# Modulation on transposed rows in the first stage of a four-stage transformer kernel

**Profiler page.** How to read it: one execution, slowest core, us unless ns; L and a number is a source line. 1 busy time by engine, 2 the same in 40 slices (tenths; PEclk the granted TensorE clock), 3 DMA queues, 4 the chain that set the end, 5 groups by cost and what they waited for, 6 DMA issues and landing times. The chain is left out here.

```text
span 4748.1 us, 102193 instructions
## 1 busy us (share of the span) xinstructions
PE 4441.4 (94%) x34800; PEld 3260.0 (69%) x34800; DVE 2779.3 (59%) x7276; ACT 2660.4 (56%) x3791; POOL 1958.8 (41%) x1813
## 2 busy tenths in 40 slices
PE   6886999999999999999999998899999996899998
PEld 5674888888888888888888886555555553444443
DVE  5763777777777777777777775322122223644443
ACT  2333888888888888888888886211111110221221
POOL 2322666666666666666666665100000001222220
PEclk9887999999999999999999998899999998999999
DMA  5778877777777877777877774311010003000000
GB/s 165 215 224 272 284 245 260 246 261 249 257 257 249 262 243 262 245 262 244 262 246 259 247 259 161 95 27 27 18 27 22 22 9 138 18 27 18 27 18 18
DMA packets 273154, 788.57 MB, mean 166 GB/s; under 512 B 85488, under 2 KB 135152, under 8 KB 198512
## 3 DMA queue, kind: packets, MB, share of 16 engines
q1 hardware_dynamic: 248976, 756.61, 48.2%
q10 hardware_dynamic: 23904, 27.66, 2.0%
HBM read 695.72 MB, written 88.47 MB: 165 GB/s over the span
## 5 line engine op out<-in xcount | busy, mean ns | idle before, releaser
L631 POOL TENSOR_TENSOR b_low<-b_probs 128x512 f16<-128x512 f32 x1536 | 1581.3, 1040 | 937.4 <-ACT b_probs L713 924.9
L640 DVE CUSTOM_DVE_ANT_0 b_scores<-b_s_bank,b_scores 128x512 f32<-128x512 f32 x2048 | 1410.2, 689 | 588.2 <-PE b_s_bank L803 512.2
L713 ACT ACTIVATE b_probs<-b_t_bank 128x512 f32<-128x512 f32 x2048 | 1213.6, 593 | 319.7 <-PE b_t_bank L797 319.6
L706 ACT ACTIVATE b_scores<-b_scores,b_shift 128x1024 f32<-128x1024 f32 x1024 | 1168.6, 1141 | 19.4 <-DVE b_lifted L645 19.4
L795 PE MATMUL b_s_bank<-b_kst,b_qst 128*128 128x512 f32 x2046 | 988.7, 483 | 23.5 <-DMA b_mask<-mask 12.1
L797 PE MATMUL b_t_bank<-b_ident,b_scores 128*128 128x128 f32 x6144 | 1003.1, 272 | 0.0
L797 PEld LDWEIGHTS b_t_bank<-b_ident,b_scores 128*128 128x128 f32 x6144 | 798.0, 140 | 143.7 <-issue 0.5
L783 PE MATMUL b_o_bank<-b_vh,b_probs 128*128 128x99 bf16 x8192 | 890.7, 208 | 1.3 <-POOL b_low L631 1.3
L784 PE MATMUL b_o_bank<-b_vh,b_low 128*128 128x66 bf16 x8192 | 862.5, 193 | 0.0
L803 PE MATMUL b_s_bank<-b_mask,b_mask_diag 128*128 128x512 fp8e4 x2046 | 779.4, 381 | 0.0
L783 PEld LDWEIGHTS b_o_bank<-b_vh,b_probs 128*128 128x128 bf16 x8192 | 711.9, 97 | 1.7 <-POOL b_low L631 1.7
(11 more groups left out here) (198 smaller groups left out, 4088.2 us busy)
## 6 DMA issues: line engine op xcount, KB each, us to landing
b_scores<-in_fside SPq DMA_DIRECT2D x512, 1024.0 KB, 5.2
b_qst<-q SPq DMA_DIRECT2D x128, 256.0 KB, 8.4
b_kst<-k SPq DMA_DIRECT2D x128, 256.0 KB, 9.0
q<-a_parts SPq DMA_DIRECT2D x32, 512.0 KB, 3.7
k<-a_parts SPq DMA_DIRECT2D x32, 512.0 KB, 10.5
v<-a_v_out ACTq DMA_DIRECT2D x8, 1584.0 KB, 17.9
b_vh<-v SPq DMA_DIRECT2D x32, 396.0 KB, 12.6
xada<-a_xada SPq DMA_DIRECT2D x8, 1024.0 KB, 14.1
```

The source lines that it names most:

```text
L631: pool.tensor_tensor(low[par][:, c, :], probs[par][:, c, :], top[par][:, c, :], ALU.subtract).then_inc(pool_low, 1)
L640: dve.tensor_tensor_reduce(scores[w][:, cols], s_bank[c % SB][:, :], scores[w][:, cols], -1.0, 3.0e38, ALU.add, ALU.min, chunk_min[w % 2][ ...
L706: act.activation(scores[w][:, cols], scores[w][:, cols], ACT.Exp, bias=shift[w][:, 0:1], scale=-1.0).then_inc(exp_done, 1)
L713: act.activation(probs[w % 2][:, c, :], t_bank[c][:, :], ACT.Copy).then_inc(copied, 1)
```

**Starting point.**

| what | value |
|---|---|
| time, median of 3 runs | 4746.26 us (4741.47 to 4752.88) |
| profiled execution's own time | 4749.88 us |
| its span | 4748.1 us |
| TensorE matmul busy | 4441.4 us (94%) |
| VectorE busy | 2779.3 us (59%) |
| ScalarE busy | 2660.4 us (56%) |
| GpSimd busy | 1958.8 us (41%) |

**Task.**

```python
emb = jax.nn.silu(_sin_emb(timestep)) @ W_ada + b_ada
scale, shift = jnp.split(emb[:, None, :], 2, axis=-1)
x = _ln(src) * (1.0 + scale) + shift
q = (x @ Wq + bq).reshape(B, S, N_HEAD, HEAD_DIM).transpose(0, 2, 1, 3)
k = (x @ Wk + bk).reshape(B, S, N_HEAD, HEAD_DIM).transpose(0, 2, 1, 3)
v = (x @ Wv + bv).reshape(B, S, N_HEAD, HEAD_DIM).transpose(0, 2, 1, 3)
```

**Modification.** The transposes now take rows that are normalised only. ScalarE applies scale and shift as it copies the transposed rows out of their bank, where each is one number per partition, once in float32 and once rounded; VectorE takes the remainder from the float32 copy. The transposes of the next chunk stand between products: behind outputs 7, 8, 9 and 10 of the 12. The transposed rows get two buffers, one of them in the space of the conditioning weights. The rows that are stored for the residual are scaled and shifted by GpSimd, from a buffer of normalised rows, ahead of its subtractions for q and k. The spread rows come through memory: the vector is transposed, stored and read back with every partition reading the same row. All loops over chunks are unrolled; the weights load in the order v, q, k, each with its own semaphore; the mask is converted in four parts; rows and mask are loaded from the queue that also stores, and v is stored after q's third output.

```diff
+        with nc.sbuf_tensor("a_w_ada", [P, KD, 2 * D], F32) as w_ada:
+            pass
+        xT = [sb(f"a_xT{i}", [P, 2, KD, CH], F32R) for i in (1, 0)][::-1]
...
+            def load_x(n):
+                wait_apart(sp, normed, n * N_NORM, sp_gate)
+                sp.dma_start(x_in[:, :, :], x_tiles[n]).then_inc(x_loaded, 16)
+
+            def store_rows(n):
+                wait_apart(sp, modulated, (n + 1) * (2 * NS), sp_gate)
+                sp.dma_start(xada_tiles[n], xada[:, :, :]).then_inc(xada_stored, 16)
+
+            load_x(1)
+            wait_apart(sp, ada_copied, 1, sp_gate)
+            sp.dma_start(ada_dram.rearrange("b (j p) -> (b j) p", p=P), ada_rows[:, :]).then_inc(ada_stored, 16)
+            wait_apart(sp, ada_stored, 16, sp_gate)
             for b in range(B):
-                with sp.Fori(0, NC) as c:
-                    n = c + b * NC
-                    wait_apart(sp, normed, n * N_LN + N_LN, sp_gate)
-                    sp.dma_start(xada_tiles[n], xada[:, :, :]).then_inc(xada_stored, 16)
-                    wait_apart(sp, mask_turned, n + 1, sp_gate)
-                    sp.dma_start(mask8_tiles[n], mask8[:, :, :].bitcast(BF16)).then_inc(mask_stored, 16)
-                    for j in range(2 * KD):
-                        wait_apart(sp, split, n * (2 * KD) + j + 1, sp_gate)
-                        dst = q_tiles if j < KD else k_tiles
-                        sp.dma_start(dst[b, j % KD, c], parts[:, j % RING, :, :].bitcast(F32)
-                                     ).then_inc(qk_stored[j % RING], 16)
-            sp.wait_ge(xada_stored, 16 * B * NC)
+                for dst, at in ((scale1, 0), (shift, D)):
+                    row = ada_dram[b, at:at + D].rearrange("(a n) -> a n", a=1)
+                    sp.dma_start(dst[:, b, :], row.to_broadcast([P, D])).then_inc(rows_in, 16)
+            store_rows(0)
+            for n in range(N):
+                b, c = divmod(n, NC)
+                if n + 2 < N:
+                    load_x(n + 2)
+                wait_apart(sp, mask_turned, (n + 1) * NS, sp_gate)
+                sp.dma_start(mask8_tiles[n], mask8[:, :, :].bitcast(BF16)).then_inc(mask_stored, 16)
+                if n + 1 < N:
+                    sp.dma_start(mask_in[:, :, :], mask_tiles[n + 1]).then_inc(mask_loaded, 16)
+                for j in range(2 * KD):
+                    wait_apart(sp, split, n * (2 * KD) + j + 1, sp_gate)
+                    dst = q_tiles if j < KD else k_tiles
+                    sp.dma_start(dst[b, j % KD, c], parts[:, j % RING, :, :].bitcast(F32)
+                                 ).then_inc(qk_stored[j % RING], 16)
+                    if j == 1 and n + 1 < N:
+                        store_rows(n + 1)
...
+            def modulate(n):
+
+                b = n // NC
+                pool.wait_ge(normed, (n + 1) * N_NORM)
+                wait(pool, xada_stored, n * 16)
+                for s in range(NS):
+                    pool.tensor_tensor(xada[:, s, :], xln[:, s, :], scale1[:, b, :], ALU.mult).then_inc(modulated, 1)
+                for s in range(NS):
+                    pool.wait_ge(modulated, n * (2 * NS) + s + 1)
+                    pool.tensor_tensor(xada[:, s, :], xada[:, s, :], shift[:, b, :], ALU.add).then_inc(modulated, 1)
+
+            pool.wait_ge(rows_in, 16 * 2 * B)
+            modulate(0)
+            for n in range(N):
+                if n + 1 < N:
+                    modulate(n + 1)
+                for j in range(2 * KD):
+                    r = j % RING
+                    pool.wait_ge(f32_copied, n * (2 * KD) + j + 1)
+                    pool.wait_ge(evacuated, n * OUTPUTS + NS + j + 1)
+                    pool.tensor_tensor(parts[:, r, 1, :], qk_f32[:, r, :], parts[:, r, 0, :],
+                                       ALU.subtract).then_inc(split, 1)
 
...
-                wait(dve, xada_stored, n * 16)
-                for s in range(NS):
-                    k = ln.mark(dve.tensor_scalar(xada[:, s, :], x_in[:, s, :], moments[:, s, 0:1],
+                wait(dve, modulated, n * (2 * NS))
+                for s in range(NS):
+                    k = ln.mark(dve.tensor_scalar(xln[:, s, :], x_in[:, s, :], moments[:, s, 0:1],
                                                   rstd[:, s:s + 1], ALU.subtract, ALU.mult))
                 assert ln.n == N_NORM
 
-            def scale_shift(n, b):
-                ln = Steps(normed)
-                ln.n = N_NORM
-                upto = lambda k: dve.wait_ge(normed, n * N_LN + k)
-                upto(N_NORM)
-                for s in range(NS):
-                    k = ln.mark(dve.tensor_tensor(xada[:, s, :], xada[:, s, :], scale1[:, b, :], ALU.mult))
-                upto(k)
-                for s in range(NS):
-                    k = ln.mark(dve.tensor_tensor(xada[:, s, :], xada[:, s, :], shift[:, b, :], ALU.add))
-                assert ln.n == N_LN
-
...
-            dve.wait_ge(ident_ready, 1)
-            for i, (b, half_at) in enumerate((b, h) for b in range(B) for h in (0, KD)):
-                if i:
-                    dve.wait_ge(row_done, i)
-                for g in range(KD):
-                    last = dve.tensor_scalar(diag[:, g, :], ident[:, :], ada[:, half_at + g, b:b + 1], None, ALU.mult)
-                last.then_inc(diag_ready, 1)
-                dve.wait_ge(row_done, i + 1)
-                dst = scale1 if half_at == 0 else shift
-                dve.tensor_copy(dst[:, b, :], pr_bank[1][:, :]).then_inc(row_copied, 1)
-            dve.wait_ge(row_copied, 2 * B)
             def lower_rows(n):
 
                 for k in range(KD):
+                    dve.wait_ge(xT_copied, n * KD + k + 1)
                     dve.wait_ge(xT_top_ready, n * KD + k + 1)
-                    dve.tensor_tensor(xT[:, 1, k, :], xT_bank[k % 2][:, :], xT[:, 0, k, :], ALU.subtract
+                    dve.tensor_tensor(xT[n % 2][:, 1, k, :], xT_f32[:, k % 2, :], xT[n % 2][:, 0, k, :], ALU.subtract
                                       ).then_inc(xT_low_ready, 1)
 
...
-            scale_shift(0, 0)
-            for b in range(B):
-                if NC > 1 or b:
-                    with dve.Fori(b * NC or 1, (b + 1) * NC) as n:
-                        lower_rows(n - 1)
-                        turn_mask(n - 1)
-                        split_values(n - 1)
-                        normalise(n)
-                        scale_shift(n, b)
-            lower_rows(B * NC - 1)
-            turn_mask(B * NC - 1)
-            split_values(B * NC - 1)
+            normalise(0)
+            dve.wait_ge(ada_done, 1)
+            for j in range(2 * KD):
+                dve.tensor_scalar(ada[:, :, j], pr_bank[0][:, j * B:(j + 1) * B], column(cols, "b_ada", j),
+                                  1.0 if j < KD else 0.0, ALU.add, ALU.add).then_inc(ada_ready, 1)
+            dve.wait_ge(ada_turned, 1)
+            dve.tensor_copy(ada_rows[:, :], pr_bank[BANKS - 1][0:B * 2 * KD, 0:P]).then_inc(ada_copied, 1)
+            lower_rows(0)
+            for n in range(N):
+                turn_mask(n, 0)
+                turn_mask(n, 1)
+                if n + 1 < N:
+                    normalise(n + 1)
+                split_values(n)
+                turn_mask(n, 2)
+                turn_mask(n, 3)
+                if n + 1 < N:
+                    lower_rows(n + 1)
 
...
+            def modulated_turn(n, k):
+
+                b = n // NC
+                by, plus = ada[:, b, k:k + 1], ada[:, b, KD + k:KD + k + 1]
+                act.wait_ge(transposed, n * KD + k + 1)
+                wait(act, xT_low_ready, n * KD + k - 1)
+                act.activation(xT_f32[:, k % 2, :], xT_bank[k % 2][:, :], ACT.Identity, bias=plus, scale=by
+                               ).then_inc(xT_copied, 1)
+                act.activation(xT[n % 2][:, 0, k, :], xT_bank[k % 2][:, :], ACT.Identity, bias=plus, scale=by
+                               ).then_inc(xT_top_ready, 1)
+
...
+            for name in "vqk":
+                act.wait_ge(weight_in[name], 16)
+                act.activation(w_parts[name][:, 0, :, :], w_f32[name][:, :, :], ACT.Copy).then_inc(w_top_ready, 1)
+            act.wait_ge(ones_ready, 2)
+            act.wait_ge(ada_ready, 2 * KD)
+            for k in range(KD):
+                modulated_turn(0, k)
+
+            for n in range(N):
+                if n + 1 < N:
+                    deviations(n + 1)
...
+                    if j == 2:
+                        act.wait_ge(v_split, (n + 1) * 3)
+                        act.dma_start(v_tiles[n], v_out.rearrange("p h s t v -> p h (s t v)")).then_inc(v_stored, 16)
+                    k = NS + j - TURN_AT
+                    if n + 1 < N and 0 <= k < KD:
+                        modulated_turn(n + 1, k)
 
...
-            pe.wait_ge(ones_ready, 1)
-            for i in range(2 * B):
-                pe.wait_ge(diag_ready, i + 1)
-                if i:
-                    pe.wait_ge(row_copied, i)
```

(192 more changed lines are left out.)

**After the run.** Change in run time: -0.5%.

The changed kernel takes 4723.76 us (median of 5 runs, 4721.37 to 4727.81), the kernel before 4749.56 us beside it: ratio 0.995, 95% interval 0.9937 to 0.9964. By the ratio that is about 24 us less (the medians differ by 25.8), where 46 were forecast; the time lies in the stated range, and the gain is about half the forecast one.

What follows compares the result with a forecast made beforehand. The first stage was taken as bound by TensorE's products plus what stands between chunks: 38 + 48 + 6 x 41 + 34 = 366 instead of 411 us, 45 less, other stages unchanged; so 4700 us, range 4675 to 4732.

Steps and rivals of the forecast that it cites:

- 38 instead of 61.57 us: First stage's start: with the row broadcast off the path, TensorE's first product comes at about 38 us instead of 61.57.
- forecast at 48 us: First chunk of the first stage: 48 us, its splits waiting behind two modulations and a store of rows.
- forecast at 34: Last chunk of the first stage: the sum's final term, 34 us.
- 41 us for a chunk: Six other chunks of the first stage: 41 us each, above a floor of about 36.5 from products and transposes.
- 10 to 13 us: GpSimd's 8 more passes a chunk, ahead of the q and k splits: 1.27 to 1.62 us each.
- The rival way: First stage: GpSimd's queue and store ring loop 47 us or more per chunk; kernel 4759 us; slower by over 0.2%: 0.06.
- A bound by a chunk's memory traffic: First stage's chunks: queues already at 0.76, 233 GB/s; the same bytes in 36.5 us would need 0.9.

**Why the gain came, and why it was half of what was forecast.**

**The main cause of the gain is the earlier first product.** The forecast said that the row broadcast, scale and shift leave the path to the first product, and put it at 38 instead of 61.57 us. It came at 36.23, 25.3 us earlier, and the next stage began 23.8 us earlier. With the first chunk's transposes made to wait for scaled and shifted rows again (and the conditioning vector's own transpose put ahead of them), the first product came at 52.76, 16.5 us later than in the changed kernel, the last chunk 15.5 us later, and the kernel took 4739.33 us beside 4743.0 for the kernel before: a ratio of 0.9994 (0.9984 to 1.0004), where the changed kernel has 0.995. No gain clear of noise was left. The other 8.8 of the 25.3 us remain in that kernel; its rows of scale and shift, read back from memory, are ready at 36.2 us, where the products with diagonal matrices had them at 51.2.

**The first chunk, forecast at 48 us, took 47.3; the last, forecast at 34, took 33.9.** The first takes 5.9 us more than before. GpSimd makes two rounds of passes ahead of its subtractions there, but these explain only part of it, so that forecast was right in size more than in reason: with the passes cut to 16 of 512 columns the chunk still took 45.9 us, and 40.2 with the mask's transfers moved behind q's fourth store as well.

**The step that failed: "41 us for a chunk" in the middle.** The six middle chunks take 45.05 us each, 45.37 before; six times 4.05 us is 24.3, more than the 21.8 us by which the stage's products ended behind the forecast's sum (387.75 and 366); the other terms came out 2.5 us shorter. The mechanism was named rightly (GpSimd's passes ahead of the subtractions, late stores, ScalarE waiting for them before it copies transposed rows), but 41 was taken as a whole and not added up from these links, and two of them were mis-sized. The passes were put at 10 to 13 us and take 17.1 (7.09 + 10.02) beside VectorE's split of the values and its conversion of the mask; beside an idle VectorE four of the eight take 5.04. The landing of q's store had no term of its own, and takes 8.5 us instead of the 3.7 of before, with the mask's 2 MB issued just ahead of it: with these behind q's fourth store it landed in 3.6 (v's store, too, had left the queues by then). The rival way, a loop of 50 us and a slower kernel, had the right loop and too long a one.

**A bound by a chunk's memory traffic is refuted.** The forecast added it as a second reason for 41. With GpSimd's passes cut to 16 columns (the stored rows left zero beyond them, so this shows a cause and is no faster version) and the mask's transfers moved behind q's fourth store, the same 9776 KB a chunk went through in 37.8 us, at 257 GB/s and 0.81 busy, and the kernel took 4673.02 us, 0.9847 of the kernel before. What memory does set is the landing: in the changed kernel the queues are full from 330 to 353 us of the seventh chunk, and q's store lands in the middle of that. So it is the order of the transfers that costs, not their sum.

**Neither half of the loop gives that alone.** With the passes cut alone the chunk took 43.9 us: q's store then waited for the mask in SP's order, and landed 11.3 us after the mask's store was issued, as in the changed kernel (11.4). With the mask moved alone it took 45.7, since the mask's later arrival held up the normalisation by 6.18 us and with it the full-length passes. So the transposes did leave TensorE's gap, as the change has it, but the gap closed no further than ScalarE's store wait allowed: in the seventh chunk TensorE now stands 6.78 us before the fourth group of transposes instead of 5.32 before the first. Over the six middle chunks its work got 8.1 us shorter (235.2 to 227.1) and its idle time 6.2 us longer (37.0 to 43.2).

What stays open is how much of the passes' share is their place ahead of the subtractions and how much is their slowing beside VectorE, since no kernel with full passes in another place was run; and how much of the landing is v's store, which no run moved by itself.

**What to carry to other kernels.**

When work moves from the engine on the path to an idle one, write out the whole loop, through stores and buffer returns, with a duration for each link, the landing of each store in its queue's order among them; an idle engine's pass costs what it takes beside its neighbours, not alone. If two links of a loop run side by side at nearly the same length, shortening one shows little (1.1 us of a chunk's 45 with the passes cut, nothing with the mask moved), and only both together tell what the loop was worth (7.3). What is taken off a prologue once, by contrast, reached the end nearly whole: 16.5 us at the first product were 15.5 at the last chunk.

**What the runs showed of the hardware that I had not expected.**

GpSimd and VectorE can slow each other almost to taking turns. Four of GpSimd's passes take 5.04 us while VectorE stands idle (at 44.81 in the changed kernel) and 10.02 us beside VectorE's split and mask conversion; the conversion of two parts of the mask takes 2.35 us alone (at 36.88) and 4.55 beside GpSimd (329.66). VectorE's row statistics cost GpSimd nothing: the four passes at 39.82, the first of them beside the statistics that run to 41.61, take 5.04 too. The Trainium skill, "SBUF — State Buffer", section "SBUF: two separate sides", says that GpSimd and those VectorE instructions that read two operands from SBUF or run in a two-port mode share one pair of ports, held for a whole instruction, so that the loser is blocked and doesn't share; the doubled times here agree.

A store's landing depends on what its queue was given just before: q's 512 KB landed 3.6 us after issue with the mask behind it, 8.5 when issued 2.8 us behind the mask's store, with the mask's 2 MB ahead of it, and 9.9 when issued 1.4 us behind it; from the mask's store it is 11.4 and 11.3 us. In the last two v's 1584 KB, issued 7.4 and 5.6 us ahead of q on another queue, were under way too. The Trainium skill, "DMA: Bandwidth & Descriptors", section "Queues, rings and completion order", says that each DMA engine takes a ring's descriptors in order; that agrees.

TensorE's granted clock read 0.75 while it stood for 6.7 us (341.0 to 347.7), and in the 5.1 us behind that 0.66, a mean between its levels of 1.2 and 2.4 GHz; 12 products took 4.25 us there (348.54) instead of 3.04. With the shortened loop the clock was 0.98 over the six middle chunks instead of 0.92.
